# Ranking stage: one-hot rows of the targets' high bits for four tiles in one VectorE operation

**Profile.** The page is one execution under the profiler, slowest core; times in us unless marked ns, Lnnn a source line. Parts: engine busy times, 40 slices in busy tenths (PEclk is TensorE's granted clock), DMA queues, the critical chain, the costliest instruction groups (busy, mean ns, idle before and its releaser), DMA issues. The chain is left out here.

```text
span 3728.4 us, 57765 instructions
## 1 busy us (share of the span) xinstructions
PE 2612.8 (70%) x14819; PEld 1967.1 (53%) x14819; DVE 2758.7 (74%) x7978; ACT 1958.4 (53%) x5767; POOL 2061.8 (55%) x1978
## 2 busy tenths in 40 slices
PE   4558783699947777779578878867768757777531
PEld 1224442466535555557466656655557756776530
DVE  8989994444479799999556667778868848878542
ACT  0003331477612466669657667768867747866110
POOL 5537775577200233334377577667737767730776
PEclk7559997799979888889789889977879979988555
DMA  2334454777469644433356577777758969944321
GB/s 68 76 82 140 150 148 127 204 245 246 145 191 318 192 136 134 133 117 93 98 176 211 185 228 242 232 225 239 238 186 264 272 221 277 284 148 111 99 88 44
DMA packets 521870, 653.96 MB, mean 175 GB/s; under 512 B 99208, under 2 KB 292294, under 8 KB 521544
## 3 DMA queue, kind: packets, MB, share of 16 engines
q1 hardware_dynamic: 455688, 549.38, 47.5%
q0 software_dynamic: 65856, 100.90, 10.0%
HBM read 436.87 MB, written 241.92 MB: 182 GB/s over the span
## 5 line engine op out<-in xcount | busy, mean ns | idle before, releaser
L1619 POOL DMA_INDIRECT look<-table_d,ids x196 | 196.9, 1004 | 631.8 <-DVEq L1595 587.1
L1944 POOL DMA_INDIRECT xg_c<-r_d,src_row x392 | 411.0, 1048 | 170.4 <-issue 116.5
L2702 POOL DMA_INDIRECT out<-x_f,out_row x196 | 202.0, 1031 | 177.9 <-DVE x_f L2768 119.0
L1944 POOL DMA_INDIRECT xg_c<-x1d_d,src_row x196 | 216.6, 1105 | 104.8 <-issue 59.5
L1944 POOL DMA_INDIRECT xg_c<-x2d_d,src_row x196 | 200.0, 1020 | 116.7 <-issue 59.2
L929 POOL DMA_INDIRECT xd<-in_x,ids x196 | 219.5, 1120 | 69.5 <-issue 52.9
L1944 POOL DMA_INDIRECT xg_c<-g1d_d,src_row x196 | 204.0, 1041 | 80.2 <-issue 59.2
L554 POOL DMA_INDIRECT rows_d<-row,slot_i x196 | 203.9, 1040 | 67.9 <-issue 52.1
L2058 ACT ACTIVATE term_c<-xg_c,scale 128x128 f32<-128x128 f32 x392 | 125.2, 392 | 173.7 <-DMA xg_c<-x1d_d,src_row 104.6
L1963 DVE TENSOR_TENSOR_SCAN agg_t_c<-flags_c,agg_t_c,term_t_c 128x512 f32<-128x512 bf16 x96 | 122.9, 1280 | 105.1 <-ACT term_t_c L2042 63.3
L327 POOL DMA_INDIRECT xs<-in_x_vec,node_i x132 | 131.8, 998 | 101.7 <-DVE hot_hi L363 63.5
(11 more groups left out here) (482 smaller groups left out, 9104.1 us busy)
## 6 DMA issues: line engine op xcount, KB each, us to landing
flags_c<-cont_d SPq DMA_DIRECT2D x245, 128.0 KB, 4.7
xm<-rows_d SPq DMA_DIRECT2D x49, 512.0 KB
m_d<-m_c SPq DMA_DIRECT2D x98, 256.0 KB
r_d<-r_c SPq DMA_DIRECT2D x98, 256.0 KB
m_in_c<-m_d SPq DMA_DIRECT2D x98, 256.0 KB
e_c<-rows_d SPq DMA_DIRECT2D x98, 256.0 KB
x_f<-in_x SPq DMA_DIRECT2D x67, 256.0 KB
out<-x_f SPq DMA_DIRECT2D x67, 256.0 KB
```

What stands on the lines that cost most here:

```text
L1619: pool.indirect_dma_start(out=look[:, t, :], out_offset=None, in_=table_d[:, :], in_offset=bass.IndirectOffsetOnAxis(ap=ids[:, 0, t:t + 1] ...
L1944: pool.indirect_dma_start(out=xg[:, s, k, :], out_offset=None, in_=table, in_offset=bass.IndirectOffsetOnAxis(ap=src_row[:, t:t + 1], axis=0),
L2702: pool.indirect_dma_start(out=out[:, :], out_offset=bass.IndirectOffsetOnAxis(ap=out_row[:, t:t + 1], axis=0), in_=x4[:, n % SF, k, :], in ...
```

**Old kernel.**

| what | before |
|---|---|
| median of 3 runs | 3725.56 us |
| profiled execution's own time | 3730.55 us |
| its span in the profile | 3728.4 us |
| mean granted TensorE clock, whole span | 0.842 |
| VectorE busy, whole span | 2758.7 us (74%) |
| ranking stage: first and last `hot_hi` operation start | 268.2 and 603.0 us |
| ranking stage: granted clock from 335 to 603 us | 1.00 |
| GpSimd issues in it | 196 scatters of 1.040 us, 64 gathers of 1.063 us |
| GpSimd idle before scatters, waiting for VectorE's slots | 13.7 us in 18 waits, the longest 6.7 us |
| next stage: first VectorE operation | 648.08 us |

**Task.**

```python
edge_index = jnp.stack([src, dst])
x = _layernorm(x + _L0_gnn_ref(x, node_vec, edge_weight, edge_attr_128, ..., edge_index), axis=-1)
x = _layernorm(x + _L1_gnn_ref(x, ..., edge_index), axis=-1)
x = _layernorm(x + _L2_gnn_ref(x, edge_attr_128, src, dst, ...), axis=-1)
x = _layernorm(x + _L3_gnn_ref(x, edge_attr_2, src, dst, ...), axis=-1)
# in each layer, for example:
agg = jax.ops.segment_sum(msg, dst, num_segments=n)
```

**Change tried.** The four one-hot rows of a group are made in one `tensor_tensor` at the group's first tile. The numbers 0 to 390 that it compares with are first copied to a bank of TensorE's result memory, `number_ps`. The waits for free `hot_hi` buffers, once per tile before, are once per group, and TensorE waits for the group's count.

```diff
+                number_ps = bank(ps, "number_ps")
...
                     dve.memset(row[:, :, :, :], 0.0).then_inc(steps_v.one(), 1)
+                    dve.tensor_copy(number_ps[:, 0:HI], lanes[:, :]).then_inc(steps_v.one(), 1)
                     settled(dve)
...
                     def hot(t):
 
-                        if t >= 8:
-                            dve.wait_ge(accrued.sem, accrued.at(t - 7))
-                            dve.wait_ge(base_read.sem, base_read.at(t - 7))
                         if t % K == 0:
+                            if t >= 2 * K:
+                                dve.wait_ge(accrued.sem, accrued.at(t - K))
+                                dve.wait_ge(base_read.sem, base_read.at(t - K))
                             if t >= 2 * K:
                                 dve.wait_ge(along.sem, along.at(t - K))
                             dve.tensor_copy(colb[:, (t // K) % 2, :, :], given[:, t:t + K, 1].unsqueeze(2).to_broadcast([P, K, P])).then_inc(spread_col.sem, 1)
-                        dve.tensor_scalar(hot_hi[:, 0, t % 8, 0:HI], lanes[:, :], part_f[:, 1, t:t + 1], None, ALU.is_equal).then_inc(hot_ready.sem, 1)
+                            dve.tensor_tensor(hot_hi[:, 0, t % 8:t % 8 + K, 0:HI], number_ps[:, 0:HI].unsqueeze(1).to_broadcast([P, K, HI]),
+                                              part_f[:, 1, t:t + K].unsqueeze(2).to_broadcast([P, K, HI]), ALU.is_equal).then_inc(hot_ready.sem, 1)
...
-                            pe.wait_ge(hot_ready.sem, hot_ready.at(t + 1))
+                            pe.wait_ge(hot_ready.sem, hot_ready.at(t // K + 1))
```

More of the change, by code:

```diff
@@ L663, in graph_kernel @@
             turned.spent(1)
-            retire([(s, TILES) for s in (hot_ready, along, based, base_read, rank_read, hot_t, run_ready, lo_ready, accrued)])
+            retire([(hot_ready, GROUPS)] + [(s, TILES) for s in (along, based, base_read, rank_read, hot_t, run_ready, lo_ready, accrued)])
             retire([(hot_used, 0), (placed, GROUPS), (spread_col, GROUPS)])
```

**Effect.** The kernel needs nearly the same time, 0.33% more.

The changed kernel takes 3735.9 us (median of 15 runs, 3724.63 to 3742.0) against 3723.88 us (median of 16 runs) for the kernel before: ratio 1.0033, 95% interval 1.0024 to 1.0042. It is slower by 12 us, inside the forecast range and outside the band of 0.2% that was called likeliest. One execution each of two experiment kernels fell into a slower state (4022 and 3836 us): their medians count it, their ratios do not.

A forecast was written before the change was run, and what follows sets the result against it. SyncE's weight loads were taken to close the ranking stage; VectorE's loop, 14 to 23 us longer, was mostly to eat GpSimd's backlog. The stage's end 0 to 4 us later gave 3728 us, range 3720 to 3737.

The forecast's parts named there:

- band of 0.2%: Whole program: time within 0.2% of the kernel before, chance 0.76, against faster 0.06 and slower 0.18.
- likeliest case: End of the ranking stage: it comes 0 to 4 us later and nothing behind it changes; within 0.2%, chance 0.76.
- The price of the new operation: VectorE's ranking loop: 1.36 us become 1.70 us a group, about 17 us over 49 groups, some 3 us coming back.
- The base wait: VectorE's ranking loop: the last tile's base matmul runs after the next group's one-hot, up to 0.2 us a group, at most 10.
- What absorbs it: GpSimd's scatters: the slower VectorE mostly eats a backlog of about four groups, 19 us; last scatters end at 627 to 637.
- What closes the stage: Ranking stage's end: SyncE's weight loads, waiting for group 43's scatter, shift by -4 to +4 us; stage ends 0 to 4 later.
- rival: Ranking stage's end: full base wait or more, final scatters close it, 8 to 10 us show, 3735 us; slower had 0.18.

**Why the prediction was right in its range and wrong in its likeliest case.**

**The main cause.** VectorE's loop in the ranking stage became 0.55 us a group longer (6.86 to 7.41 us, 49 groups), its last slots come 26.7 us later (608.42 to 635.13), and GpSimd, which scatters by those slots and whose last scatters must land before the stage ends, had only half of that in slack. The first 12 to 13 us cost nothing; from there on GpSimd's end follows VectorE's one for one (627.56 to 640.90), and the next stage starts 13.1 us later. This is shown by two kernels. With the four old operations grouped as in the change, the loop ended at 620.86 us, 12.4 later than before, and the program took 3723.4 us against 3723.9, ratio 1.0001. The new form makes the other 14.3 us of the longer loop. With the new form of the operation and no grouping, the loop ended at 635.78 and the program took 3735.1 us, as slow as the changed kernel at 3735.9. Wherever VectorE's loop was the longer one, in five kernels with ends from 620.9 to 679.8 us, GpSimd's last issue ended 5.76 to 5.77 us behind it.

**The price of the new operation: right.** It was forecast that 1.36 us of four operations become 1.70 us, some 14 us in all with what the old ones lost beyond their best. The loop's rows give 1.39 and 1.70, 0.31 x 49 = 15 us. Why four in one save nothing: the new form takes 0.48 us for 391 elements and 1.70 for 1564 (start to next start), which is 1.04 ns for each further element, while the old one goes through 391 in 0.34 to 0.35 us, at most 0.9 ns each with its fixed part in it. Merging pays the new form's fixed part once (1.91 us for four single ones, 1.70 for the merged one), but each element costs more than before. The Trainium skill, "VectorE: DVE Perf Modes", section on the perf-mode tier table, gives fp32 `tensor_scalar` in SBUF twice the rate and `tensor_tensor` only the plain one; this case's rows agree in direction, 0.48 against 0.35 us for 391 elements from start to start, a ratio of 1.4 with the fixed parts in it.

**The base wait: right mechanism, sized too small.** It was said that the base of a group's last tile would wait up to 0.2 us, at most 10 us in all, because its matmul now runs only after the next group's one-hot. Measured 0.27 us a group, 13 us. The usual wait is 0.13 us. What was missing are 8 of the 49 groups, in which the wait was 0.8 us because TensorE ran the two matmuls at a granted clock of 0.50, in 1.64 us instead of 0.90; they alone add some 6 us. This took VectorE's loop to 26.7 us beyond the old end, where 14 to 23 were forecast. Why the clock fell in these groups is not known: TensorE had idled 1.05 us before it, but the kernel before idled 1.18 to 1.89 us at the same place with its clock at 1.00.

**What absorbs it: right.** GpSimd did eat its backlog: 19.1 us behind VectorE before, 5.8 after, which is the last group's four scatters, as forecast. Its end moved by 13.3 us, to 640.90, where 627 to 637 was forecast; the 4 us beyond are those by which VectorE's loop end (635.13) lies beyond its own forecast of 622 to 631.

**What closes the stage: the step that failed.** The forecast's likeliest case took SyncE's weight loads as the last work, with only 0 to 4 us of delay, because they were the last rows of the stage, issued until 641.4 us while GpSimd stopped at 627.6. Two things were wrong with it. The loads start when the scatter of group 43 (of 0 to 48) has landed, and that group's slots came at 600.1 us, not 587 to 595, so even the first load moved by 10.4 us. And the loads are not what the stage waits for: it ends 8.0 us after the last packet of GpSimd's scatters, in both kernels (640.07 to 648.08, 653.15 to 661.16). With the loads spread over the loop in both kernels, the changed kernel was still 13.4 us later at the next stage and 14 us slower in the medians (3723.5 against 3709.8). The loads matter to both kernels in another way: while they are in flight the last scatters land late, 12.5 and 12.3 us behind the last issue, where with the loads spread it is 1.1 us. The last row of a stage was read as its bound; that GpSimd's last issue, 14 us earlier, was followed by a landing that the timeline does not list was not considered.

**What was luck.** The forecast also named a rival: the base wait costs its full 0.2 us or more, the final scatters close the stage, 8 to 10 us show, 3735 us. That is what happened in kind, and it had been given too small a chance. That its total fits to a microsecond is partly luck: it was added to 3725.56 us, the median of 3 runs, where 16 runs give 3723.88, and the slowing was 12 us, not 8 to 10. The stated range held because its upper end made room for this rival; the central figure of 3728 us had the stage's end wrong.

**Where the reading in TensorE's result memory comes in.** It is the good half of the change. With the numbers in SBUF and all else equal the operation lasts as long (1.783 us), but GpSimd's issues average 1.181 us instead of 0.989 and the program takes 3761.0 us. The Trainium skill, "SBUF — State Buffer", section "Who interferes with whom", says that a VectorE instruction with two SBUF inputs contends with GpSimd's reads, and that one with at most one, outside the two-port modes, does not. The rows agree on both counts. With two SBUF inputs a scatter issue that begins during the operation takes 1.73 to 2.58 us; with one, those that overlap it average 0.985 us and the others 0.992. That it is the reading by GpSimd's issue which is held up is the skill's account; no run here singles it out.

**What to carry to other kernels.**

Before an engine's loop is made longer because another one is behind it anyway, count both per turn and over the whole stage: the slack is a number (here about 13 us over 49 groups), and what exceeds it comes through nearly in full (13.3 us of GpSimd's end, 12 us of the total). Merging small VectorE operations did not pay here because the merged form is slower per element: the compare of one tensor with one number per partition had a faster form than the compare of two tensors. And the engine with the last row in a stage need not be what closes it: look in the source for what the stage waits for, read from the DMA rows when that landed, and move the other work elsewhere in both kernels to see whether the difference stays.

**What the runs showed of the hardware that was not expected.**

- A `tensor_tensor` with both inputs in SBUF held up GpSimd's indirect-DMA issues that began while it ran, to its end: 36 scatters took 1.73 to 2.58 us, each ending 0.85 to 0.89 us behind the 1.78 us operation. Those already begun took 0.98 to 1.03. With one input in TensorE's result memory the same operation held up none (0.989 us on average). The old one-hot operations did so a little: scatters that overlap one averaged 1.081 us, the others 0.990.
- In 7 of 42 groups the granted clock fell to 0.50 for 3.4 us, just after TensorE had resumed from 1.05 us of idle time; two matmuls then took 1.64 us instead of 0.90. The other groups have the same idle time and no drop, and the kernel before has 1.18 to 1.89 us and no drop. The mean clock over the loop was 0.96 after the change and 1.00 before.
- With 49 loads of up to 64 KB in SyncE's queue at a stage's end, the last packet of GpSimd's scatters came 12.5 us behind their last issue; with the loads spread over the loop it came 1.1 us behind. That was worth 14 us in the kernel before (3723.9 to 3709.8 us).
- From the last packet of the scatters to the next stage's first VectorE operation it was 8.0 to 8.2 us in all eight kernels, whatever else was in flight.
